# A first table of 17 certain tiles for a routed mixture of experts, run between the steps of the last batch

## The chip, the cores and the metric

The kernel runs on one core of one Trainium2 chip. The metric is the device time of one execution in microseconds. The engines are TensorE (PE in the rows; PEld is its weight load), VectorE (DVE), ScalarE (ACT), GpSimd (POOL) and SyncE (SP), which only issues transfers here. Each engine runs its instructions in the order written; semaphores tie them together.

## The reference

```python
x = x + layernorm(attention(layernorm(x), w_in, b_in, w_out, b_out))
x = x + layernorm(moe(layernorm(x), centroid, Wg, bg, W1, b1, W2, b2))

def attention(x, ...):            # x: 8 batches x 256 tokens x 128, 16 heads of 8
    q, k, v = split(x @ w_in.T + b_in)
    att = softmax(q k^T * scale)  # over m
    opt = einsum('blmh,blhd->blhd', att, v)   # v of the row itself
    return opt @ w_out.T + b_out

def moe(x, ...):                  # 2048 tokens, 8 experts, hidden 342
    dist = distance of each token to each centroid
    w, sel = top_k(dist, 2);  w = softmax(w)
    out = 0
    for e in range(8):
        h = silu(xs @ Wg[e] + bg[e]) * (xs @ W1[e] + b1[e])
        out += we[:, e:e+1] * (h @ W2[e] + b2[e])
```

The 2 x 2048 token and expert pairs are sorted by expert into tiles of 128 rows, and each tile runs through the three products of its expert alone.

## The kernel before, in words

**Attention.** A stage for each of the 8 batches (256 tokens, two row tiles) has 8 slots, one for each pair of head groups. In a slot TensorE makes scores into one of three pairs of PSUM banks (L356), VectorE takes row maxima (`row_max`, L714), and ScalarE the exponentials with their row sums (`exps`, L562). Row maxima run two slots ahead of the exponentials. Slots also carry the work that follows the attention of the batch before: `weight_values`, `transpose_opt`, `project_out`, `attn_stats`, `add_attn`, `mid_stats`, `norm_mid`, `transpose_x2`, `centroid_dots`, `route`, `pick_experts`, `positions`, `take_positions`. GpSimd computes the root of each layer norm (`ln_root`, L983), normalizes a later batch's input, and scatters the batch's normalized rows to the HBM tensor `xs`, where every expert has a region of its own (`send_rows`, L995, four scatters for a batch). The first of these scatters waits until all of `xs` has been filled with pad rows, one transfer of 9 MB that SP issues after the weights (`xs_clear`).

**Folded weights.** A layer-normalized row sums to zero, so its last element is minus the sum of the others. The kernel therefore subtracts the last row of each expert's Wg and W1 from the other 127 rows, and the free 128th row holds the bias. TensorE does this with a product by `drop` (L405), 16 of them with 342 columns: 4 in the first stage, through a PSUM bank that VectorE empties (`early_fold`, L792), and 12 after the last stage, which ScalarE empties (`late_folds`, L579).

**The end of the attention.** The last batch has no later stage to carry its steps. They run one after another after its last exponential, with the late folds between them. Then 12 dependent VectorE steps on one partition turn the experts' row counts into `table` (L871 to L895): for each of 39 tiles (`TILES` = 2 * 2048 / 128 + 7) its expert and its first row in `xs`.

**The expert tiles.** SP reads the table and loads tile after tile from `xs` into a ring of 8 buffers (`xt`, L298); a buffer is free when the scatter of its earlier tile has landed (`y_sent`). In step i TensorE makes the gate and up products of tile i (L495), transposes the rows of tile i + 2 (L488), transposes h of tile i - 1 (L503) and makes the second product of tile i - 2 (L512). ScalarE applies silu, empties the transposed rows and takes y; VectorE multiplies (`hidden`, L900) and empties h (`evacuate_hT`, L906); GpSimd scatters y to the HBM tensor `ys` (L1057). Before the first of these GpSimd computes all distances by a power (`dist`, L1052). At the end SP loads `ys` back in order, and the two parts of each token are mixed, normalized and added.

Of the kernel before, what the change touches and what calls it, by code (L numbers as in the profile page):

```python
# [11 lines left out]
def sandwich_layer(nc, x, w_qk, b_qk, w_v, b_v, w_o, b_o, cent, wg, bg, w1, b1, w2, b2, parts, head_rows,  # L12
# [9 lines left out]
    HC = 3  # L22
# [18 lines left out]
    TI = TILES + 1  # L41
# [3 lines left out]
    EARLY = 4  # L45

    ctx = ExitStack()
    with ctx:
# [26 lines left out]
        w_raw = sb("w_raw", [128, 2, E, H])  # L75
# [34 lines left out]
        end_at = sb("end_at", [1, E])  # L110
        tile_start_i = sb("tile_start_i", [1, E, TOK // 128], i32)
        tile_start = sb("tile_start", [1, E, TOK // 128])
        begun = sb("begun", [1, E, TOK // 128])
        tiles = sb("tiles", [1, E])
        low_i = sb("low_i", [1, E, E], i32)
        low = sb("low", [1, E, E])
        tiles_low = sb("tiles_low", [1, E, E])
        tiles_to = sb("tiles_to", [1, E])
        skip = sb("skip", [1, E])
        tile_no_i = sb("tile_no_i", [1, TI, E], i32)  # L120
        tile_no = sb("tile_no", [1, TI, E])
        past = sb("past", [1, TI, E])
        past_skip = sb("past_skip", [1, TI, E])
        tile_e = sb("tile_e", [1, TI])
        tile_row = sb("tile_row", [1, TI])
        tile_row0 = sb("tile_row0", [1, TI])
        table = sb("table", [1, 2, TI], i32)
# [34 lines left out]

        def pair_banks(n):

            return psum[:, 2 * n % SCORE_BANKS:2 * n % SCORE_BANKS + 2, :]
# [31 lines left out]
        fold_ps = sem("fold_ps")  # L197
        folded = sem("folded")
        folded_act = sem("folded_act")
# [32 lines left out]
        table_step = sem("table_step")  # L232
        table_ready = sem("table_ready")
# [28 lines left out]
        def _(sp):  # L262
# [21 lines left out]
            sp.dma_start(w2_sb[HP:HP + 1, :, 0, :], b2.rearrange("(a e) d -> a e d", a=1)).then_inc(w2_here, 16)  # L284
            with nc.allow_non_contiguous_dma("bias rows"):
# [5 lines left out]
            sp.wait_ge(rows_sent, 16 * 2 * NT)  # L291
            sp.wait_ge(table_ready, 1)
            for first in range(0, TI, 4):
                _, row = nc.values_load_multi_w_load_instructions(table[0:1, 1, first:first + 4],
                                                                  engines=[mybir.EngineType.SP], min_val=0, max_val=DUMMY)
                for i in range(first, min(first + 4, TILES)):
                    need(sp, y_sent[i % XBUF], 16 * (i // XBUF))
                    sp.dma_start(xt[:, i % XBUF, :], xs[bass.ds(row[i - first], 128), :]).then_inc(xt_in[i % XBUF], 16)  # L298
# [18 lines left out]
        def _(pe):  # L317
# [69 lines left out]
            def positions(b):  # L387
# [8 lines left out]
                if b == NB - 1:  # L396
                    for every in range(NT):
                        nc.tensor.matmul(bank_b[:, END:END + E], ones_b[:, :], both[:, every, :],
                                         start=(every == 0), stop=False)
                    last = nc.tensor.matmul(bank_b[:, END:END + E], ones_b[:, :], starts_b[:, :], start=False, stop=True)  # L400
                last.then_inc(pos_ps, 1)

            def fold(f, bank):

                nc.tensor.matmul(bank[:, 0:H], drop[:, :], w_raw[:, f % 2, f // 2, :], start=True, stop=True)\  # L405
                    .then_inc(fold_ps, 1)

            def early_fold(f):
                if f == 0:
                    pe.wait_ge(gu_here, 2 * 16)  # L410
                need(pe, folded, f)
                fold(f, bank_b)

            def late_folds(first, end):
                for f in range(first, end):
                    need(pe, folded_act, f - EARLY - SCORE_BANKS + 1)
                    fold(f, psum[:, (f - EARLY) % SCORE_BANKS, :])

            def slot(s, p):
# [49 lines left out]
            transpose_opt(NB - 1)  # L469
            pe.wait_ge(exp_done, NU * NB)  # L470
            late_folds(EARLY, EARLY + 1)
            project_out(NB - 1)
            late_folds(EARLY + 1, EARLY + 5)
            transpose_x2(NB - 1)
            late_folds(EARLY + 5, EARLY + 6)
            centroid_dots(NB - 1)
            late_folds(EARLY + 6, EARLY + 7)
# [647 lines left out]
```

## Time and profile before

| what | value |
|---|---|
| time, median of 3 runs | 349.14 us (348.93 to 350.5) |
| time of the profiled execution | 349.38 us |
| its span, first to last instruction | 347.6 us |
| busy: TensorE, weight load | 236.6 us, 170.7 us |
| busy: VectorE, ScalarE, GpSimd | 184.6 us, 197.9 us, 118.5 us |
| mean granted TensorE clock | 0.772 of full speed |

The profile comes from one execution. Times are microseconds from the start of the span. The busy time of an engine is an average over stages with different limits, so a change is judged in the stretch that it touches. "Idle before" is the time an engine stood still ahead of an instruction, with what ended it.

### The profile page before, as it was taken

The numbers are of one execution on the slowest core, as the hardware profiler recorded it, in microseconds if no ns is written. First come the engines' busy times: TensorE is split into PE (matmuls) and PEld (weight loads), VectorE is DVE, ScalarE is ACT, GpSimd is POOL, SyncE is SP. The second block draws the span as 40 slices with busy tenths as digits, with TensorE's granted clock in tenths as the row PEclk, the third lists the DMA queues.
The fourth block names the chain that finished last, engine by engine and source line by source line (L and its number), as shares of the span: only waits on it lengthen the run. The fifth ranks groups of instructions, "written<-read, shape, count | busy, mean of one in ns | idle before, by whom it ended". The sixth has DMA issues, their size and how long they took to land.

```text
span 347.6 us, 5545 instructions
## 1 busy us (share of the span) xinstructions
PE 236.6 (68%) x1475; PEld 170.7 (49%) x1475; DVE 184.6 (53%) x612; ACT 197.9 (57%) x742; POOL 118.5 (34%) x145
## 2 busy tenths in 40 slices
PE   2796575865858657786687643979999999992000
PEld 1554354543545445464365432658777777772000
DVE  4265496684966849658494440433343443432670
ACT  1398588696886968869685340323333343332471
POOL 4220013442334423351233340283334344343162
PEclk9996685676856758558565985898999999998555
DMA  5999995423100000000000002011121211201822
GB/s 129 330 284 275 276 274 140 94 1 11 25 1 31 2 8 25 2 31 0 15 19 17 17 31 63 2 36 46 51 61 48 60 50 55 62 17 37 215 60 61
DMA packets 45846, 25.75 MB, mean 74 GB/s; under 512 B 8621, under 2 KB 44648, under 8 KB 45816
## 3 DMA queue, kind: packets, MB, share of 16 engines
q1 hardware_dynamic: 43254, 21.12, 26.4%
q0 software_dynamic: 2272, 4.27, 3.8%
q8 instruction: 13, 0.21, 0.2%
q14 instruction: 17, 0.14, 0.1%
q10 hardware_dynamic: 290, 0.00, 0.0%
HBM read 10.81 MB, written 15.03 MB: 74 GB/s over the span
## 4 chain that ended last, share of the span: by engine, by line
PE 49%; DVE 21%; ACT 14%; issue 5%; DMA 5%; POOL 2%; SPq 1%; POOLq 0%; ACTq 0%
PE psum L495 14%; PE psum L356 11%; DVE neg_max L714 10%; ACT psum L562 10%; PE psum L512 7%; PE psum L503 4%; PE psum L321 2%; ACT q_head L552 2%; PE psum L341 2%; PE psum L332 2%; PE psum L383 2%; PE psum L488 2%; DVE moe L947 1%; PE psum L405 1%; DMA ys<-y_rows,xt 1%
## 5 line engine op out<-in xcount | busy, mean ns | idle before, releaser
L562 ACT ACTIVATE psum<-psum,neg_max 128x256 f32<-128x256 f32 x256 | 115.9, 469 | 26.5 <-DVE neg_max L714 26.4
L714 DVE TENSOR_REDUCE neg_max<-psum 128x2 f32<-128x512 f32 x128 | 80.8, 684 | 49.0 <-PE psum L356 49.0
L356 PE MATMUL psum<-k_all,q_head 32*128 32x256 f32 x512 | 68.0, 555 | 13.6 <-ACT psum L562 12.1
L495 PE MATMUL psum<-w_gu,xtT 128*128 x156 | 55.3, 478 | 4.6 <-DVE h_sb L900 3.2
L562 ACT ACTIVATION_READ_ACCUMULATOR psum<-psum,neg_max 128x1 f32 x256 | 58.4, 228 | 0.0
L356 PEld LDWEIGHTS psum<-k_all,q_head 32*128 32x128 f32 x512 | 41.2, 261 | 32.0 <-ACT psum L562 20.4
L900 DVE TENSOR_TENSOR h_sb<-psum,silu 128x342 f32<-128x342 f32 x39 | 20.1, 515 | 67.7 <-ACT silu L638 67.7
L1057 POOL DMA_INDIRECT ys<-y_rows,xt x39 | 38.0, 974 | 51.1 <-ACT y_rows L643 47.6
L995 POOL DMA_INDIRECT xs<-rows,pos_u x32 | 32.2, 1005 | 61.3 <-DVE pos_u L788 54.0
L638 ACT ACTIVATE silu<-psum 128x342 f32<-128x342 f32 x39 | 17.8, 457 | 44.0 <-PE psum L495 44.0
L495 PEld LDWEIGHTS psum<-w_gu,xtT 128*128 128x128 f32 x156 | 28.1, 201 | 15.2 <-issue 8.1
L512 PE MATMUL psum<-w_sb,hT 114*128 (+1 forms) x234 | 33.3, 279 | 0.6 <-ACT y_rows L643 0.6
L512 PEld LDWEIGHTS psum<-w_sb,hT 114*128 114x128 f32 (+1 forms) x234 | 29.8, 195 | 1.0 <-issue 1.0
L643 ACT ACTIVATE y_rows<-psum 128x128 f32<-128x128 f32 x39 | 10.8, 278 | 21.7 <-PE psum L512 21.7
L906 DVE COPY hT<-psum 114x384 f32<-114x384 f32 x39 | 21.4, 549 | 2.2 <-PE psum L503 2.2
L503 PE MATMUL psum<-ident,h_sb 128*114 128x128 f32 x117 | 19.6, 277 | 0.1
L983 POOL TENSOR_TENSOR rstd_attn<-var_eps_attn,rsqrt_pow 128x2 f32<-128x2 f32 x8 | 5.8, 726 | 37.5 <-DVE var_eps_attn L694 37.5
L488 PE MATMUL psum<-ident,xt 128*128 128x128 f32 x39 | 11.2, 288 | 10.6 <-DMA xt<-xs 10.2
L321 PE MATMUL psum<-ident,opt 128*128 128x128 f32 x16 | 5.5, 448 | 17.2 <-DVE opt L727 17.2
L503 PEld LDWEIGHTS psum<-ident,h_sb 128*114 128x114 f32 x117 | 14.0, 136 | 6.1 <-issue 0.6
L405 PE MATMUL psum<-w_raw,drop 128*128 128x342 f32 x32 | 13.6, 548 | 3.7 <-DVE w_gu L792 3.7
L633 ACT ACTIVATE xtT<-psum 127x128 f32<-127x128 f32 x39 | 10.6, 272 | 9.4 <-PE psum L488 9.4
(145 smaller groups left out, 310.6 us busy)
## 6 DMA issues: line engine op xcount, KB each, us to landing
xs<-pad_rows SPq DMA_DIRECT2D x1, 9042.0 KB, 39.6
xt<-xs SPq DMA_DIRECT2D x39, 66.0 KB, 1.8
y_in<-ys SPq DMA_DIRECT2D x8, 256.0 KB, 4.5
w_raw<-in_wg SPq DMA_DIRECT2D x1, 1368.0 KB, 7.2
w_raw<-in_w SPq DMA_DIRECT2D x1, 1368.0 KB, 10.4
w_sb<-in_w SPq DMA_DIRECT2D x1, 1368.0 KB
x_all<-in_x SPq DMA_DIRECT2D x8, 128.0 KB, 6.6
out<-out_sb SPq DMA_DIRECT2D x8, 128.0 KB, 1.9
```

The lines of the kernel that those rows point to most:

```text
L356: last = nc.tensor.matmul(pair_banks(n)[:, i, half * L:(half + 1) * L], q_head[group, s % 2, 2 * jp + half, t * 128:(t + 1) * 128], k_all[ ...
L488: nc.tensor.transpose(psum[:, 4, 0:128], xt[:, i % XBUF, 0:D], ident[:, :])\
L495: last = nc.tensor.matmul(bank_gu(i, m), xtT[:, i % 3, :], w_gu[:, m, bass.ds(e, 1), :], start=True, stop=True)
L503: last = nc.tensor.transpose(psum[0:HP, 5 + i % 2, c * 128:(c + 1) * 128], h_sb[:, i % 2, c * HP:(c + 1) * HP], ident[:, :])
L512: last = nc.tensor.matmul(psum[:, 7, 0:D], hT[0:k, i % 2, c, :], w2_sb[0:k, bass.ds(e, 1), c, :], start=(c == 0), stop=(c == HC - 1))
L562: last = nc.scalar.activation(scores, scores, ACT.Exp, bias=neg_max[:, s % 2, 2 * p + i, half:half + 1], accum_out=row_sum[:, s % 2, at:at ...
L638: nc.scalar.activation(silu[:, i % 2, :], psum[:, 2 * (i % 2), 0:H], ACT.Silu).then_inc(silu_done, 1)
L714: nc.vector.tensor_reduce(neg_max[:, s % 2, 2 * p + i, :], pair_banks(n)[:, i, :].rearrange("p (h m) -> p h m", h=2), AX.X, ALU.max, negat ...
L900: nc.vector.tensor_tensor(h_sb[:, i % 2, :], psum[:, 2 * (i % 2) + 1, 0:H], silu[:, i % 2, :], ALU.mult)\
L906: nc.vector.tensor_copy(hT[0:HP, i % 2, :, :], psum[0:HP, 5 + i % 2, 0:HC * 128].rearrange("p (c s) -> p c s", c=HC))\
L995: nc.gpsimd.indirect_dma_start(xs[:, :], bass.IndirectOffsetOnAxis(ap=pos_u[:, b, k, t:t + 1], axis=0), rows[:, T * b + t, k, :], None, bo ...
L1057: nc.gpsimd.indirect_dma_start(ys[:, :], bass.IndirectOffsetOnAxis(ap=xt[:, i % XBUF, D:D + 1].bitcast(u32), axis=0), y_rows[:, i % XBUF, ...
```

## The change

It does five things. (1) From the counts of the first six batches (`KNOWN`) a first table is made: 6 x 512 rows fill at least 17 whole tiles (`FIRST`) whatever the routing. `first_table` stands in VectorE's second slot of the last stage. A second table for the other 22 tiles (`REST`) is made from the final counts, less what was taken. (2) The tile loop starts right after the last exponential. Transposes of tiles 0 and 1 stand in the last stage; the last batch's steps are placed between tile steps 0 to 8 of each engine. (3) The folds move to GpSimd: the weights are loaded straight into `w_gu`, the last row of each expert's matrix is loaded into all 128 partitions of `w_drop`, and GpSimd subtracts, 6 folds in the first stage and 2 in each of the next five. These loads stand behind all of x and ahead of the pads. (4) GpSimd sends y of tiles 0 to 3, then the last batch's rows, then the other tiles; the power for the distances stands before the scatter of tile 14. (5) h's transpose has one PSUM bank instead of two, the second product another bank.

The core of the diff:

```diff
-    EARLY = 4
+    KNOWN = NB - 2
+    FIRST = -((E * 127 - 2 * L * KNOWN) // 128)
+    REST = TILES - FIRST
@@ sync
-            sp.dma_start(w_raw[:, 0, :, :], wg.rearrange("e d h -> d e h")).then_inc(gu_here, 16)
-            sp.dma_start(w_raw[:, 1, :, :], w1.rearrange("e d h -> d e h")).then_inc(gu_here, 16)
             for b in range(2, NB):
                 load_x(b)
+            sp.dma_start(w_gu[:, 0, :, :], wg.rearrange("e d h -> d e h")).then_inc(gu_here, 16)
+            sp.dma_start(w_gu[:, 1, :, :], w1.rearrange("e d h -> d e h")).then_inc(gu_here, 16)
+            for m, w in enumerate((wg, w1)):
+                sp.dma_start(w_drop[:, m, :, :], w[:, KEEP:D, :].rearrange("e a h -> a e h").to_broadcast([128, E, H]))\
+                    .then_inc(drop_here, 16)
             sp.wait_ge(pads_done, 2)
...
+            sp.wait_ge(table_a_ready, 1)
+            load_tiles(table_a, 0, FIRST, 16 * 2 * T * KNOWN)
+            sp.wait_ge(table_b_ready, 1)
+            load_tiles(table_b, FIRST, REST, 16 * 2 * NT)
@@ tensor
-                if b == 0:
-                    pe.wait_ge(folded, EARLY)
+                if b == KNOWN:
+                    pe.wait_ge(end_read, 1)
...
+                if b in (KNOWN - 1, NB - 1):
+                    for every in range(T * b + T):
+                        last = nc.tensor.matmul(bank_b[:, END:END + E], ones_b[:, :], both[:, every, :],
+                                                start=(every == 0), stop=(every == T * b + T - 1))
...
-                need(pe, hT_ready, i - 1)
+                need(pe, hT_ready, i)
...
-                    project_v(s)
-                if p == 7 and s >= 1:
-                    positions(s - 1)
-                if s == 0 and 3 <= p < 3 + EARLY:
-                    early_fold(p - 3)
+                    if s < NB - 1:
+                        project_v(s)
+                    else:
+                        transpose_xt(0)
+                        transpose_xt(1)
+                if p == 7:
+                    if s >= 1:
+                        positions(s - 1)
+                    if s == NB - 1:
+                        pe.wait_ge(xtT_ready, 2)
+                        project_v(s)
...
+            load_experts(table_a, 0, 0)
+            pe.wait_ge(exp_done, NU * NB)
             for i in range(TILES + 2):
+                if i % 4 == 2 and i + 2 < FIRST:
+                    load_experts(table_a, 0, i + 2)
+                if i == FIRST - 2:
+                    pe.wait_ge(table_b_ready, 1)
+                if i >= FIRST - 2 and (i + 2 - FIRST) % 4 == 0 and i + 2 < TILES:
+                    load_experts(table_b, FIRST, i + 2 - FIRST)
                 if i < TILES:
                     gate_up(i, experts[i])
+                if i == 0:
+                    transpose_opt(last_b)
                 if i + 2 < TILES:
                     transpose_xt(i + 2)
                 if 1 <= i <= TILES:
                     transpose_h(i - 1)
+                if i == 1:
+                    project_out(last_b)
                 if 2 <= i:
                     second_product(i - 2, experts[i - 2])
+                if i == 4:
+                    transpose_x2(last_b)
+                if i == 5:
+                    centroid_dots(last_b)
+                if i == 7:
+                    positions(last_b)
@@ scalar
+                if p == 6 and s == NB - 1:
+                    evacuate_xtT(0)
+                    evacuate_xtT(1)
...
             for i in range(TILES + 2):
                 if i < TILES:
                     gate_silu(i)
+                if i == 0:
+                    evacuate_optT(NB - 1)
...
+                if i == 4:
+                    evacuate_x2T(NB - 1)
@@ vector
+            def take_counts(b):
+                dve.wait_ge(pos_ps, b + 1)
+                to = seen if b < NB - 1 else ended
+                nc.vector.tensor_copy(to[:, :], bank_b[0:1, END:END + E]).then_inc(end_read, 1)
...
+                if p == 1 and s == NB - 1:
+                    first_table()
+                if p == 5 and s == NB - 1:
+                    second_table_base()
...
             for i in range(TILES + 1):
                 if i < TILES:
                     hidden(i)
                 if i >= 1:
                     evacuate_hT(i - 1)
                 if i == 1:
+                    attn_stats(last_b)
+                if i == 2:
+                    add_attn(last_b)
+                    mid_stats(last_b)
+                if i == 3:
+                    norm_mid(last_b)
+                if i == 5:
+                    route(last_b)
+                    pick_experts(last_b)
+                if i == 7:
+                    take_positions(last_b)
+                    take_counts(last_b)
+                if i == 8:
+                    second_table()
@@ gpsimd
-                if s >= 1:
+                if 1 <= s < NB:
                     send_rows(s - 1)
+                for f in range(folds_to(s - 1), folds_to(s)):
+                    fold(f)
+            def folds_to(s):
+                return 0 if s < 0 else min(6 + 2 * s, NF)
+            def fold(f):
+                if f == 0:
+                    pool.wait_ge(gu_here, 2 * 16)
+                    pool.wait_ge(drop_here, 2 * 16)
+                nc.gpsimd.tensor_tensor(w_gu[0:KEEP, f % 2, f // 2, :], w_gu[0:KEEP, f % 2, f // 2, :],
+                                        w_drop[0:KEEP, f % 2, f // 2, :], ALU.subtract).then_inc(folded, 1)
...
+            for i in range(4):
+                send_y(i)
+            send_rows(NB - 1)
+            for i in range(4, TILES):
+                if i == 14:
+                    pool.wait_ge(dist_step, 4)
+                    nc.gpsimd.tensor_tensor(dist[:, :, :], dist_sq[:, :, :],
+                                            root_pow[:, :].rearrange("p (t k) -> p t k", k=2), ALU.pow).then_inc(dist_ready, 1)
+                send_y(i)
```

`first_table` is 14 VectorE steps on one partition, built like the old table: which 128-row tiles are full (`full`, `whole`), their running sum over the experts cut at 17 (`taken_to`, `taken`), and for 20 tile numbers (`TA`) the expert (`tile_e_a`) and the first row (`tile_row_a`). `second_table` has 12 steps of its own for 24 tile numbers (`TB`), and `second_table_base` 3 that don't need the last counts.

## Rows read from the trace of the kernel before

**Rows 1.** Two stretches: length, busy time of each engine, clock, DMA share, GB/s

```profile
188.30:214.90 26.60, 13.68 (x92) 9.05 (x92) 7.83 (x42) 8.09 (x17) 9.17 (x11) 0.76 0.11 32
236.00:312.00 76.00, 73.22 (x440) 57.75 (x439) 30.37 (x62) 27.81 (x93) 30.27 (x32) 0.99 0.18 51
```

**Rows 2.** Timeline, attention's end, first gate product: start, length, [idle <-releaser]

```profile
186.62 0.25 ACT L562 ACTIVATION_READ_ACCUMULATOR psum<-psum,neg_max 128x1 f32 x1
...
214.91 2.64 PE L495 MATMUL psum<-w_gu,xtT 128*128 x4 [1.45 <-issue]
```

**Rows 3.** Timeline of TensorE and ScalarE in the first stage

```profile
27.75 0.84 PE L405 MATMUL psum<-w_raw,drop 128*128 128x342 f32 x2 [1.97 <-DVE w_gu L792]
...
37.61 0.45 ACT L562 ACTIVATE psum<-psum,neg_max 128x256 f32<-128x256 f32 x1 [2.55 <-DVE neg_max L714]
```

**Rows 4.** GB/s in 40 slices; pads' KB, us to landing; timeline of SP, GpSimd

```profile
GB/s 129 330 284 275 276 274 140 94 1 11 25 1 31 2 8 25 2 31 0 15 19 17 17 31 63 2 36 46 51 61 48 60 50 55 62 17 37 215 60 61
...
xs<-pad_rows SPq DMA_DIRECT2D x1, 9042.0 KB, 39.6
...
15.61 0.91 SPq L281 DMA_DIRECT2D xs<-pad_rows  x1
...
62.38 1.22 POOL L995 DMA_INDIRECT xs<-rows,pos_u  x1 [6.95 <-DVE pos_u L788]
...
69.93 0.73 POOL L983 TENSOR_TENSOR rstd_attn<-var_eps_attn,rsqrt_pow 128x2 f32<-128x2 f32 x1 [2.48 <-DVE var_eps_attn L694]
```

**Rows 5.** Groups of instructions: count | busy, mean ns | idle before

```profile
L1071 POOL TENSOR_TENSOR out_sb<-moe_n,x_all 128x512 f32<-128x512 f32 x4 | 5.1, 1265 | 3.1 <-ACT moe_n L670 3.1
```

**Rows 6.** Timeline: the table's first and last step; ScalarE, last stage

```profile
201.51 0.28 DVE L871 TENSOR_TENSOR begun<-end_at,tile_start 1x128 f32<-1x128 f32 x1
...
204.99 0.17 DVE L895 TENSOR_SCALAR table<-tile_row 1x40 int32<-1x40 f32 x1
...
180.46 0.45 ACT L562 ACTIVATE psum<-psum,neg_max 128x256 f32<-128x256 f32 x1 [0.41 <-DVE neg_max L714]
```

**Rows 7.** Timeline of TensorE after the attention: the last batch's products

```profile
188.34 0.69 PE L321 MATMUL psum<-ident,opt 128*128 128x128 f32 x2 [1.90 <-DVE opt L727]
...
189.96 0.64 PE L372 MATMUL psum<-wo_sb,optT 128*128 128x128 f32 x2
...
191.24 0.64 PE L373 MATMUL psum<-bo_sb,ident 128*128 128x128 f32 x2
...
197.75 0.61 PE L383 MATMUL psum<-cent_w,x2T 128*128 128x8 f32 x4
...
199.56 0.18 PE L392 MATMUL psum<-both,before_b 128*128 128x8 bf16 x1 [0.52 <-DVE both L778]
...
200.80 0.17 PE L400 MATMUL psum<-starts_b,ones_b 128*128 128x8 bf16 x1
```

**Rows 8.** Timeline of ScalarE: the second transposed tile

```profile
213.50 0.28 ACT L633 ACTIVATE xtT<-psum 127x128 f32<-127x128 f32 x1 [0.63 <-PE psum L488]
```

**Rows 9.** Timeline of GpSimd and TensorE around the ninth tile

```profile
223.47 5.47 POOL L1052 TENSOR_TENSOR dist<-dist_sq,root_pow 128x32 f32<-128x32 f32 x1 [16.36 <-DVE dist_sq L926]
...
229.13 1.04 POOL L1057 DMA_INDIRECT ys<-y_rows,xt  x1 [0.20 <-issue]
...
229.94 1.32 PE L495 MATMUL psum<-w_gu,xtT 128*128 x4
...
233.28 0.38 PE L488 MATMUL psum<-ident,xt 128*128 128x128 f32 x1 [2.02 <-DMA xt<-xs]
...
235.37 2.05 PE L495 MATMUL psum<-w_gu,xtT 128*128 x4
...
238.36 1.32 PE L495 MATMUL psum<-w_gu,xtT 128*128 x4
```

**Rows 10.** Timeline of GpSimd: the last batch's four scatters, first and last

```profile
202.22 1.07 POOL L995 DMA_INDIRECT xs<-rows,pos_u  x1 [4.99 <-DVE pos_u L788]
...
206.14 0.97 POOL L995 DMA_INDIRECT xs<-rows,pos_u  x1 [0.30 <-issue]
```

More of the change, by code:

```diff
@@ L108, in sandwich_layer @@
         spare = sb("spare", [128, 1])
[L110 to L114, printed above, removed]
+        MT = TOK // 128
+        seen = sb("seen", [1, E])
+        grid_i = sb("grid_i", [1, E, MT + 1], i32)
+        grid = sb("grid", [1, E, MT + 1])
+        full = sb("full", [1, E, MT])
+        whole = sb("whole", [1, E])
@@ L161, in sandwich_layer, with bank_xtT @@
         DOT, POS, END = 0, T * E, 2 * T * E
+        def bank_xtT(i):
+            return bank_a if i < 2 else psum[:, 4, :]
         def pair_banks(n):
@@ new lines, in positions, with bank_gu, transpose_xt, gate_up @@
+                last.then_inc(pos_ps, 1)
+            def bank_gu(i, m):
+                return psum[:, 2 * (i % 2) + m, 0:H]
+            def transpose_xt(i):
+                pe.wait_ge(xt_in[i % XBUF], 16 * (i // XBUF + 1))
+                need(pe, xtT_ready, i)
+                if i == 0:
+                    pe.wait_ge(opt_ready, NB - 1)
+                nc.tensor.transpose(bank_xtT(i)[:, 0:128], xt[:, i % XBUF, 0:D], ident[:, :])\
+                    .then_inc(xtT_ps, 1)
+            def gate_up(i, e):
+                pe.wait_ge(xtT_ready, i + 1)
+                need(pe, h_ready, i - 1)
+                for m in range(2):
+                    last = nc.tensor.matmul(bank_gu(i, m), xtT[:, i % 3, :], w_gu[:, m, bass.ds(e, 1), :],
+                                            start=True, stop=True)
+                last.then_inc(gu_ps, 1)
@@ new lines, in transpose_h, with second_product @@
+            def transpose_h(i):
+                pe.wait_ge(h_ready, i + 1)
+                need(pe, hT_ready, i)
+                for c in range(HC):
+                    last = nc.tensor.transpose(psum[0:HP, 5, c * 128:(c + 1) * 128],
+                                               h_sb[:, i % 2, c * HP:(c + 1) * HP], ident[:, :])
+                last.then_inc(hT_ps, 1)
+            def second_product(i, e):
+                pe.wait_ge(hT_ready, i + 1)
+                need(pe, y_ready, i)
+                for c in range(HC):
+                    k = HP + (c == 0)
+                    last = nc.tensor.matmul(bank_a[:, 0:D], hT[0:k, i % 2, c, :],
+                                            w2_sb[0:k, bass.ds(e, 1), c, :], start=(c == 0), stop=(c == HC - 1))
+                last.then_inc(y_ps, 1)
@@ L485, in transpose_xt @@
-            def transpose_xt(i):
-                pe.wait_ge(xt_in[i % XBUF], 16 * (i // XBUF + 1))
-                need(pe, xtT_ready, i)
-                nc.tensor.transpose(psum[:, 4, 0:128], xt[:, i % XBUF, 0:D], ident[:, :])\
-                    .then_inc(xtT_ps, 1)
-            def gate_up(i, e):
-                pe.wait_ge(xtT_ready, i + 1)
-                need(pe, h_ready, i - 1)
-                for m in range(2):
-                    last = nc.tensor.matmul(bank_gu(i, m), xtT[:, i % 3, :], w_gu[:, m, bass.ds(e, 1), :],
-                                            start=True, stop=True)
-                last.then_inc(gu_ps, 1)
@@ new lines, in _, with load_experts @@
+            experts = {}
+            def load_experts(table, first, at):
+                _, some = nc.values_load_multi_w_load_instructions(table[0:1, 0, at:at + 4], engines=[mybir.EngineType.PE],
+                                                                   min_val=0, max_val=E - 1)
+                for j, e in enumerate(some):
+                    experts[first + at + j] = e
+            load_experts(table_a, 0, 0)
+            pe.wait_ge(exp_done, NU * NB)
+            last_b = NB - 1
```

336 lines of the change are left out of this document (162 added, 174 removed).

## The prediction

> **What bounds the kernel now.** I read the page's slices first: the attention part ends near 187 us, the expert tiles fill about 215 to 312, and between them lies a stretch in which no engine is full. The table of stretches makes this exact: in the 26.6 us from 188.3 to 214.9 TensorE has 13.68 us of work at a granted clock of 0.76, while in the 76 us from 236 to 312 it is busy for 73.22 us at 0.99 [rows 1]. So the tiles are bound by TensorE, and the gap before them by a chain of small steps of the last batch: output projection, two layer norms, routing, positions, four scatters, the table, the first loads. The last exponential ends at 186.62 + 0.25 = 186.87 and the first gate product starts at 214.91, 28.04 us later [rows 2]. That is the prize: six batches fill 17 tiles for certain, and these need nothing of the last batch.
>
> In the tile stretch 31 tiles take 76.0 us, 2.45 us each [rows 1], so what the change inserts on TensorE there is paid in full, and what it inserts on VectorE is paid beyond about 1.3 us a tile (2.45 less 30.37 / 31 = 0.98 busy [rows 1]).
>
> **Part 1: where the tiles can start.** Five terms lie ahead of them.
>
> *Folds off TensorE and VectorE.* In the first batch the four early folds sit between score products: the second waits 1.97 us for VectorE to empty the first, and the exponentials at the batch's end wait 2.55 us for scores [rows 3]. Without them the first batch ends some 2.5 us or more earlier. I count this as nothing, because the next term sets the second batch's end whatever happens before it.
>
> *The two broadcast loads.* They put 2 x 128 x 8 x 342 x 4 bytes = 2.8 MB ahead of the 9.04 MB of pads in the same queue. The pads were issued at 15.61 and landed 39.6 us later, at 55.2, and GpSimd's first scatter, which needs them, began at 62.38 [rows 4]. The DMA moved 330 GB/s in the slice with most of the weights and about 275 with pads [rows 4]; no row has a load that reads one HBM row 128 times. At 330 or 275 the loads take 8.5 or 10.2 us; I take 9.3, so pads land at 64.5. Then GpSimd's order decides: four scatters (62.38 to 69.93 - 2.48 = 67.45, that is 5.07 us), two folds, then the root for the next batch's layer norm, which began at 69.93 before after an idle 2.48 us [rows 4]. A fold subtracts 342 columns; the nearest row is an addition of 512 columns at 1265 ns [rows 5], so 0.85 us by columns and 1.27 at most; I take 0.87. 64.5 + 0.2 to react (an estimate) + 5.1 + 1.75 = 71.55 against 69.93: 1.6 us late, and VectorE, which waits for this root with row maxima queued behind it, passes it on to ScalarE. In later batches the two folds (1.75 us, 2.5 at most) hide in that 2.48 us of idle time: nothing. The six folds of the first batch can start when the two loads have landed, some 20 us before the first scatter, and take 5.2 us: nothing too.
>
> *The first table.* Fourteen dependent VectorE steps are put behind a row maximum in the last batch's second slot. The present table runs from 201.51 to 204.99 + 0.17 = 205.16: 3.65 us for twelve steps, five of which handle 320 elements [rows 6]. Two steps more and half as many elements: I take 3.4, bounds 2.7 and 4.2. Nothing covers it: ScalarE there already waits 0.41 us for maxima [rows 6], and every later maximum moves with the table.
>
> *Two transposed tiles in ScalarE's order.* Between the last two pairs it empties two tiles; with the second transpose in between this cost 0.28 + 0.63 + 0.28 = 1.2 us [rows 8]. The twelve added count products and the copy of counts in the batch before: 0.5. TensorE has v's product and the register loads behind those copies: 0.5, between 0 and 1.4 (its idle time before the first gate product now is 1.45 [rows 2]).
>
> Sum: 1.6 + 3.4 + 1.2 + 0.5 + 0.5 = 7.2. The first gate product starts at 186.87 + 7.2 = 194.1 instead of 214.91: **20.8 us gained.**
>
> **Part 2: what the tiles take on.** The last batch's work now stands in TensorE's order between tiles: the transpose of opt (0.69), the output projection (189.96 to 191.88, 1.92 at a low clock; I take 1.5), the second transpose (0.45), dots (0.61) and positions with counts (199.56 to 200.97, 1.41, of which one product falls away: 1.3) [rows 7]. Sum 4.55, bounds 3.7 (all at full clock) and 5.2. One register load more: 0.4. On VectorE the pieces are under 1.5 us each, except the second table.
>
> *The stall that goes.* Today the distances' power holds GpSimd for 5.47 us before the first scatter to ys; the ring of eight tiles runs dry, TensorE waits 2.02 us for the ninth tile, and then works at half clock (its next gate product takes 2.05 us, not 1.32): two steps take 238.36 - 229.94 = 8.42 us instead of 4.9, a cost of 3.5 [rows 9]. The power moves behind the 14th scatter. GpSimd has some 1.1 us free per tile by then, so the scatter is about 4.3 us late. The ring bears 3.9: a tile's rows are ready 0.3 us after its step, eight tiles on the transpose wants them 3 x 2.45 + 1.3 - 0.3 = 8.35 us later, and scatter to usable tile takes 4.15 (229.13 to 233.28) plus 0.3 [rows 9]. So 0.5 remains. Net -3.0.
>
> *The stall that comes.* GpSimd sends tiles 0 to 3, then waits in order for the last batch's positions, which VectorE takes at step 7, and sends that batch's four scatters before tile 4. From the end of the positions' product to the first of the four: 202.22 - 200.97 = 1.25; the four: 206.14 + 0.97 + 0.3 - 202.22 = 5.2 [rows 10]; then 4.15 until tile 12, which takes tile 4's place, can be transposed: 10.6 us. TensorE has steps 8 and 9 and a gate product meanwhile: 2 x 2.45 + 1.3 = 6.2. It stands still for 4.4 us, and as in [rows 9] loses some 1.5 more at the lower clock: 5.9, bounds 3 and 8. The second table, 3.65 us on VectorE at step 8, would alone stop TensorE for about 1.4 us; it lies inside this stall, so it adds nothing. If the stall were gone, it would show.
>
> Sum of part 2: 4.55 + 0.4 - 3.0 + 5.9 + 0.3 for small waits of the chain = 8.15. After the last tile nothing changes.
>
> **Total.** The profiled execution took 349.38 us, 0.24 above the median of the runs. 349.38 - 20.8 + 8.15 = 336.7; against the median 336.5. I say 336.8.
>
> **Rivals.**
> *More gain.* ScalarE has maxima in hand when the table starts and VectorE catches up, or GpSimd's scatters come out in time for tile 12, because TensorE between tiles is slower than I count. Half of the table and two thirds of the stall less: 331. Against it: the 0.41 us wait in [rows 6], and the strict order on GpSimd.
>
> *The broadcast loads at half the weights' rate.* Nothing in the profile excludes it. They then take 18.6 us, the pads land 9.3 us later, and each of these is paid one for one through GpSimd's first scatter: 346. [...]
>
> *Slower: the broadcast loads crawl.* One mechanism, at the pads: it decides from a rate of about 129 GB/s for the two loads (21.7 us, 12.4 more than counted, which eats the gain); at a quarter of the weights' rate they take 37 us and the time is 336.8 + 28 = 365. For it: all 1024 pieces of a load read eight rows. Against it: the pads, a source repeated as often though in SBUF, run at the common 275 GB/s.
>
> **How the numbers follow.** My sum 0.67, more gain 0.14, half rate 0.10, crawl 0.06, anything else on the far side 0.03. Range 329 to 346: the lower end is the sum with table 2.7, chain 3.7, stall 3 and the first term at zero (about 330), the upper end the half rate. Half a per cent, 1.75 us, is what measurement of this kernel can tell from no change: faster 0.89, same 0.04, slower 0.07.
>
> **What would show it.** First gate product near 194; pads landing near 64.5 and GpSimd's first xs scatter right behind them; a wait of ScalarE for maxima of about 3 us in the last batch; TensorE idle 4 to 5 us before tile 12's transpose, its releaser the load of xt; no wait of 2 us at tile 8. Wrong if pads land after 70, if GpSimd's folds take well over 1.2 us and delay the roots in every batch, or if TensorE waits for the second table's tiles at step 15.

## The result

The changed kernel takes 338.44 us (median of 4 runs, 335.5 to 340.22) against 349.03 us (4 runs, 347.3 to 350.5): a ratio of 0.9674, 95% interval 0.9624 to 0.9724. The forecast was 336.8. The profiled execution took 338.38 us with a span of 336.6 us.

Three moments in the trace split the span: the root of the sixth batch's attention norm on GpSimd, the first gate product and the last. The changed kernel, then the kernel before in brackets: root 158.14 (155.87), first gate product 193.63 (214.91), last 298.83 (310.62), end of the span 336.6 (347.6). So the tiles start 21.3 us earlier, their stretch is 9.5 us longer (105.2 against 95.7), and the rest is 0.8 us longer: -21.3 + 9.5 + 0.8 = -11.0, which is 338.38 less 349.38. The roots and the last gate products in the timelines, first of the changed kernel and then of the kernel before (the first gate products stand below and in [rows 2]):

```profile
158.14 0.72 POOL L1068 TENSOR_TENSOR rstd_attn<-var_eps_attn,rsqrt_pow 128x2 f32<-128x2 f32 x1
...
298.83 1.32 PE L456 MATMUL psum<-w_gu,xtT 128*128 x4
```

```profile
155.87 0.72 POOL L983 TENSOR_TENSOR rstd_attn<-var_eps_attn,rsqrt_pow 128x2 f32<-128x2 f32 x1 [1.89 <-DVE var_eps_attn L694]
...
310.62 1.32 PE L495 MATMUL psum<-w_gu,xtT 128*128 x4
```

**The front of the kernel.** First SyncE's queue and GpSimd in the timeline of the changed kernel (start, length, engine, line, [idle before <- what ended it]), between them the row of the pads among the DMA issues (KB, us to landing); they answer to [rows 4].

```profile
11.19 2.82 SPq L309 DMA_DIRECT2D w_drop<-in_wg  x1
14.04 4.01 SPq L309 DMA_DIRECT2D w_drop<-in_w  x1
18.10 3.20 SPq L312 DMA_DIRECT2D xs<-pad_rows  x1
...
xs<-pad_rows SPq DMA_DIRECT2D x1, 9042.0 KB, 46.3
...
29.74 5.23 POOL L1119 TENSOR_TENSOR w_gu<-w_gu,w_drop 127x342 f32<-127x342 f32 x6 [3.94 <-DMA w_drop<-in_w]
45.46 0.73 POOL L1068 TENSOR_TENSOR rstd_attn<-var_eps_attn,rsqrt_pow 128x2 f32<-128x2 f32 x1 [10.48 <-DVE var_eps_attn L725]
65.49 1.22 POOL L1080 DMA_INDIRECT xs<-rows,pos_u  x1 [12.89 <-issue]
...
70.56 1.78 POOL L1119 TENSOR_TENSOR w_gu<-w_gu,w_drop 127x342 f32<-127x342 f32 x2
72.29 0.74 POOL L1068 TENSOR_TENSOR rstd_attn<-var_eps_attn,rsqrt_pow 128x2 f32<-128x2 f32 x1
```

VectorE's step that the second batch's root needs, in the same timeline, and the first batch's root in the kernel before:

```profile
66.83 0.17 DVE L725 TENSOR_SCALAR var_eps_attn<-mean_var_attn 128x2 f32<-128x2 f32 x1
```

```profile
48.29 0.73 POOL L983 TENSOR_TENSOR rstd_attn<-var_eps_attn,rsqrt_pow 128x2 f32<-128x2 f32 x1 [22.94 <-DVE var_eps_attn L694]
```

The pads are issued at 18.10 and land 46.3 us later, at 64.4; before they landed at 55.2 [rows 4], 9.2 us earlier. The scatter now begins after 12.89 us in which GpSimd waited for nothing that the profile names; before, its wait ended with the positions of VectorE [rows 4]. The pads have taken their place, and they are 14% of the chain that ended last, where the kernel before has none of them. The first batch's root is 2.8 us earlier (45.46; before 48.29), the second batch's 2.4 us later (72.29 against 69.93 [rows 4]). So the folds do shorten the first stage: ScalarE's wait of 2.55 us for maxima near its end [rows 3] is 0.47 (the loads of x, which now stand ahead of the weights, were not tried alone). What comes behind takes that and more. VectorE was done with what the second batch's root needs at 67.00; the root starts 5.2 us later because the scatters hold GpSimd until 70.55 (3.5 us) and the two folds behind them until 72.29 (another 1.7).

**The last batch.** VectorE and ScalarE around the first table, and ScalarE's two transposed tiles (they answer to [rows 6, 8]):

```profile
176.00 2.48 DVE L745 TENSOR_REDUCE neg_max<-psum 128x2 f32<-128x512 f32 x4 [2.80 <-PE psum L395]
178.40 0.27 DVE L830 TENSOR_TENSOR full<-seen,grid 1x128 f32<-1x128 f32 x1
...
181.52 0.17 DVE L858 TENSOR_SCALAR table_a<-tile_row_a 1x20 int32<-1x20 f32 x1
...
183.19 0.45 ACT L600 ACTIVATE psum<-psum,neg_max 128x256 f32<-128x256 f32 x1 [2.71 <-DVE neg_max L745]
185.91 0.45 ACT L600 ACTIVATE psum<-psum,neg_max 128x256 f32<-128x256 f32 x1 [0.78 <-DVE neg_max L745]
...
190.92 0.28 ACT L617 ACTIVATE xtT<-psum 127x128 f32<-127x128 f32 x1 [0.63 <-PE psum L449]
...
192.80 0.22 ACT L600 ACTIVATION_READ_ACCUMULATOR psum<-psum,neg_max 128x1 f32 x1
```

The table takes 178.40 to 181.69, 3.3 us. ScalarE then stands still for 2.71 us for maxima, where it waited 0.41 before [rows 6]. VectorE itself had stood still for 2.80 us just ahead of the row maximum that the table follows: there was room for the table, one step earlier.

**The tiles.** TensorE around tile 12, GpSimd's order there, and the clock in a window behind the standstill (length, busy time of PE, PEld, DVE, ACT, POOL, clock, DMA share, GB/s); they answer to [rows 9, 10]:

```profile
193.63 2.64 PE L456 MATMUL psum<-w_gu,xtT 128*128 x4 [0.78 <-ACT psum L600]
...
221.80 1.41 PE L456 MATMUL psum<-w_gu,xtT 128*128 x4 [0.55 <-issue]
...
227.23 0.48 PE L449 MATMUL psum<-ident,xt 128*128 128x128 f32 x1 [4.01 <-DMA xt<-xs]
229.42 2.49 PE L456 MATMUL psum<-w_gu,xtT 128*128 x4
...
233.59 1.32 PE L456 MATMUL psum<-w_gu,xtT 128*128 x4
...
256.05 0.33 PE L449 MATMUL psum<-ident,xt 128*128 128x128 f32 x1 [0.88 <-DMA xt<-xs]
```

```profile
210.93 0.97 POOL L1124 DMA_INDIRECT ys<-y_rows,xt  x1 [0.32 <-issue]
217.88 0.97 POOL L1080 DMA_INDIRECT xs<-rows,pos_u  x1 [5.99 <-DVE pos_u L819]
...
221.72 0.97 POOL L1080 DMA_INDIRECT xs<-rows,pos_u  x1 [0.30 <-ACT y_rows L627]
222.99 0.97 POOL L1124 DMA_INDIRECT ys<-y_rows,xt  x1 [0.30 <-issue]
```

```profile
229.40:232.00 2.60, 2.60 (x8) 1.56 (x7) 0.00 (x0) 0.33 (x2) 0.97 (x1) 0.50 0.11 27
```

GpSimd sends tile 3's rows at 210.93, stands still 5.99 us for the last batch's positions, sends four scatters, and tile 4's rows leave at 222.99. Tile 12 needs their buffer: TensorE stands still for 4.01 us, then works at a granted clock of 0.50 (the lower level, 1.2 GHz), and its gate product takes 2.49 us instead of 1.32. Two steps take 233.59 - 221.80 = 11.79 us instead of 4.9. Near 256 a smaller wait of 0.88 us remains, behind the distances' power.

### The profile page after: what moved, and what is told of

Its sections match the earlier page's. It is cut to its first block, busy times and chain, and to the rows that moved or that the text cites. A ratio compares the mean times of both kernels' runs of the same rounds, so it can differ in the third digit from the quotient of the medians.

```text
span 336.6 us, 5547 instructions
## 1 busy us (share of the span) xinstructions
PE 229.0 (68%) x1454; PEld 166.8 (50%) x1454; DVE 185.3 (55%) x626; ACT 192.6 (57%) x730; POOL 132.3 (39%) x163
## 4 chain that ended last, share of the span: by engine, by line
PE 37%; DMA 20%; DVE 13%; ACT 13%; SPq 5%; issue 5%; POOL 3%; POOLq 0%
DMA xs<-pad_rows 14%; PE psum L456 12%; ACT psum L600 9%; PE psum L395 7%; PE psum L473 6%; DVE neg_max L745 5%; PE psum L464 3%; DMA ys<-y_rows,xt 3%; SPq L309 2%; DMA xt<-xs 2%; PE psum L360 2%; DMA y_in<-ys 2%; PE psum L380 2%; PE psum L422 2%; PE psum L449 1%
## 5 line engine op out<-in xcount | busy, mean ns | idle before, releaser
L745 DVE TENSOR_REDUCE neg_max<-psum 128x2 f32<-128x512 f32 x128 | 80.6, 682 | 46.5 <-PE psum L395 46.3
L395 PE MATMUL psum<-k_all,q_head 32*128 32x256 f32 x512 | 73.1, 573 | 17.6 <-ACT psum L600 16.0
L395 PEld LDWEIGHTS psum<-k_all,q_head 32*128 32x128 f32 x512 | 45.0, 270 | 36.5 <-ACT psum L600 25.2
L600 ACT ACTIVATION_READ_ACCUMULATOR psum<-psum,neg_max 128x1 f32 x256 | 59.3, 232 | 0.0
L1119 POOL TENSOR_TENSOR w_gu<-w_gu,w_drop 127x342 f32<-127x342 f32 x16 | 14.2, 921 | 4.0 <-DMA w_drop<-in_w 3.9
L590 ACT ACTIVATE q_head<-psum,q_scale 128x256 f32<-128x256 f32 x32 | 15.1, 523 | 0.0
## 6 DMA issues: line engine op xcount, KB each, us to landing
xs<-pad_rows SPq DMA_DIRECT2D x1, 9042.0 KB, 46.3
```

The costliest lines, as they stand in the source:

```text
L395: last = nc.tensor.matmul(pair_banks(n)[:, i, half * L:(half + 1) * L], q_head[group, s % 2, 2 * jp + half, t * 128:(t + 1) * 128], k_all[ ...
L590: nc.scalar.activation(q_head[:, b % 2, j, :], bank_a[:, 0:L], ACT.Copy, scale=q_scale[:, j:j + 1])\
L600: last = nc.scalar.activation(scores, scores, ACT.Exp, bias=neg_max[:, s % 2, 2 * p + i, half:half + 1], accum_out=row_sum[:, s % 2, at:at ...
L745: nc.vector.tensor_reduce(neg_max[:, s % 2, 2 * p + i, :], pair_banks(n)[:, i, :].rearrange("p (h m) -> p h m", h=2), AX.X, ALU.max, negat ...
```

## The experiments

Each of the first four edits the changed kernel in one respect (the fourth in two that belong together), timed four times beside a kernel before of 350.2 us (7 runs); the changed kernel's ratio of 0.9674 would be 338.8 there, and differences are taken between ratios, times 350. The fifth edits the kernel before, and the last two combine; these three stand beside 350.34 us (15 runs) with 10, 6 and 6 runs.

**The table one step earlier.**

```diff
+                if p == 0 and s == NB - 1:
+                    first_table()
...
-                if p == 1 and s == NB - 1:
-                    first_table()
```

> The first table stands one slot earlier, ahead of the row maximum for which VectorE stood idle 2.80 us waiting for scores; nothing else changes. Theory (the 3.3 us of the first table are paid in full where it stands, because every later row maximum moves with it): 2.8 of 3.4 us vanish, 335.6 us against the changed kernel's 338.4, and ScalarE's waits of 2.71 and 0.78 us for maxima in the last stage go to under 0.8 in sum. Rival (ScalarE or TensorE bounds that stage and the table's waits only replace others): within 0.7 us of 338.4.

Measured: 335.73 us, ratio 0.9586 (0.9519 to 0.9654), 3.1 us less than the changed kernel, with intervals that leave 0.1 to 6. The trace is sharper. In the timeline of this kernel the row maximum follows the table without idle time:

```profile
174.60 0.27 DVE L830 TENSOR_TENSOR full<-seen,grid 1x128 f32<-1x128 f32 x1
...
177.72 0.39 DVE L858 TENSOR_SCALAR table_a<-tile_row_a 1x20 int32<-1x20 f32 x1
177.80 2.47 DVE L745 TENSOR_REDUCE neg_max<-psum 128x2 f32<-128x512 f32 x4
...
178.51 0.45 ACT L600 ACTIVATE psum<-psum,neg_max 128x256 f32<-128x256 f32 x1 [1.75 <-DVE neg_max L745]
184.95 0.45 ACT L600 ACTIVATE psum<-psum,neg_max 128x256 f32<-128x256 f32 x1 [0.78 <-DVE neg_max L745]
```

The wait of 2.71 us is gone; the wait ahead of it grew from 1.45 to 1.75. From the sixth batch's root to the first gate product it takes 33.06 us instead of 35.49: the table's place costs 2.4 us. The root itself is 1.5 us later in this execution (159.61 against 158.14), ahead of anything that the edit touches, so the two spans show less of the gain than this stretch. In its new place the same 14 steps cost almost nothing: before, it was 31.0 us from that root to the last exponential (155.87 to 186.87 [rows 2]), and 31.0 + 1.2 for the two transposed tiles + 0.6 to the first gate product leave 0.3 of 33.06 for the table and the added count products together.

**The last rows' scatters between other scatters.**

```diff
-            for i in range(4):
+            for i in range(6):
                 send_y(i)
-            send_rows(NB - 1)
-            for i in range(4, TILES):
+            for j in range(4):
+                send_last_row(j)
+                send_y(6 + j)
+            for i in range(10, TILES):
```

`send_last_row(j)` is one of the four scatters of `send_rows`.

> GpSimd's order alone changes: tiles 0 to 5 are scattered before it waits for the last batch's positions, and the four scatters of that batch's rows alternate with those of tiles 6 to 9. Theory (the 4.01 us in which TensorE waits for tile 12, and the half clock after it, come from four row scatters put in one block ahead of tile 4): the wait goes, 6 to 7 us less, 332 us. Rival (the second table's 3.3 us on VectorE stop TensorE at the same place anyway): a stall of 1.4 us or more stays near step 9 or 10, with a slow clock behind it, and the gain is 3 us or less.

Measured: 330.12 us, ratio 0.9436 (0.9373 to 0.9499), 8.3 us less. In its timeline of TensorE there is no standstill at tile 12; the step with the second table is slightly longer, and the wait behind the distances' power stays:

```profile
221.20 1.41 PE L456 MATMUL psum<-w_gu,xtT 128*128 x4 [0.55 <-issue]
...
223.03 0.51 PE L464 MATMUL psum<-ident,h_sb 128*114 128x128 f32 x3 [0.32 <-DVE hT L909]
...
224.18 1.32 PE L456 MATMUL psum<-w_gu,xtT 128*128 x4
226.44 1.32 PE L456 MATMUL psum<-w_gu,xtT 128*128 x4
...
249.00 0.33 PE L449 MATMUL psum<-ident,xt 128*128 128x128 f32 x1 [0.99 <-DMA xt<-xs]
```

The stretch of the tiles is 97.31 us (194.43 to 291.74) instead of 105.20. Of these 7.9 us, 6.6 lie in the two steps at tile 12 (5.24 here, 11.79 there). About one more lies at the start: from the first to the third gate product it takes 5.72 us here and 6.79 in the changed kernel, because the clock comes back sooner (the second gate product takes 1.48 us instead of 2.48). This is no gain of the edit as far as the traces tell: without the edit the same stretch takes 6.13 to 6.87, and 6.30 in a later kernel that has it. The second table is now uncovered: the step from 221.20 to 224.18 takes 2.98 us, with TensorE waiting for VectorE's copy of h, where another that starts with a product of 1.41 us takes 2.36 (210.04 to 212.40), so 0.6 us.

**Twelve tile buffers.** One line, `XBUF = 12` for `XBUF = 8`; GpSimd's order stays.

> The ring of tiles has 12 buffers instead of 8, so tile 12 takes the buffer of tile 0, whose scatter is long done; GpSimd's order stays as it is. Theory: no wait for xt at tile 12, and none near tile 22 behind the power of the distances, about 7 to 8 us less, 331 us. Rival (the scatters themselves are late and delay more than the ring): TensorE still waits, for rows of the second table's tiles or in ScalarE's y, and less than half of that is gained.

Measured: 329.64 us, ratio 0.9435 (0.9377 to 0.9494), 8.4 us less. TensorE in its timeline has no wait for a load at either place:

```profile
221.47 1.41 PE L456 MATMUL psum<-w_gu,xtT 128*128 x4 [0.55 <-issue]
222.72 0.27 PE L449 MATMUL psum<-ident,xt 128*128 128x128 f32 x1
224.30 1.32 PE L456 MATMUL psum<-w_gu,xtT 128*128 x4
...
247.90 0.27 PE L449 MATMUL psum<-ident,xt 128*128 128x128 f32 x1
```

The tiles take 96.36 us. Two quite different edits, the order on GpSimd and the number of buffers, remove the same stall; so it is the ring that runs dry behind GpSimd's order, and not the second table or the last batch's positions, which both kernels keep. The larger ring also removes the wait near 256.

**The pads ahead of the broadcast loads.** The loads move behind the pads, and the folds into the second to sixth stage, ahead of the rows' scatters.

```diff
+            sp.wait_ge(pads_done, 2)
+            sp.dma_start(xs[:, :].rearrange("(n p) r -> p n r", p=128),
+                         pad_rows[:, :].unsqueeze(1).to_broadcast([128, ROWS // 128, ROW])).then_inc(xs_clear, 16)
             for m, w in enumerate((wg, w1)):
                 sp.dma_start(w_drop[:, m, :, :], w[:, KEEP:D, :].rearrange("e a h -> a e h").to_broadcast([128, E, H]))\
                     .then_inc(drop_here, 16)
-            sp.wait_ge(pads_done, 2)
-            sp.dma_start(xs[:, :].rearrange("(n p) r -> p n r", p=128),
-                         pad_rows[:, :].unsqueeze(1).to_broadcast([128, ROWS // 128, ROW])).then_inc(xs_clear, 16)
...
+                for f in range(folds_to(s - 1), folds_to(s)):
+                    fold(f)
                 if 1 <= s < NB:
                     send_rows(s - 1)
-                for f in range(folds_to(s - 1), folds_to(s)):
-                    fold(f)
...
-                return 0 if s < 0 else min(6 + 2 * s, NF)
+                return 0 if s < 2 else min(4 + 3 * (s - 2), NF)
```

> The two broadcast loads stand behind the pads instead of ahead of them, and the 16 folds run in stages 2 to 6, ahead of each stage's row scatters, where GpSimd has 6.8 us idle. Theory (the pads, 9 us later than before, hold GpSimd's first scatter, and with it the root of the second batch, and so eat what the first stage gained by losing its folds): pads land near 55, the second batch's root for the layer norm starts near 67 instead of 72.29, and the time falls by about 5 us to 333.4. Rival (stages are bound elsewhere and take up the 2.4 us delay): less than 1.5 us.

Measured: 331.01 us, ratio 0.9462 (0.9413 to 0.9511), 7.4 us less, more than the 5 expected. SyncE and GpSimd in its timeline:

```profile
11.20 3.45 SPq L309 DMA_DIRECT2D xs<-pad_rows  x1
...
59.51 1.22 POOL L1080 DMA_INDIRECT xs<-rows,pos_u  x1 [6.95 <-DVE pos_u L819]
...
67.05 0.72 POOL L1068 TENSOR_TENSOR rstd_attn<-var_eps_attn,rsqrt_pow 128x2 f32<-128x2 f32 x1 [2.48 <-DVE var_eps_attn L725]
```

The pads land at 58.0 (11.20 + 46.8), not near 55 as expected: 2.8 us later than in the kernel before, though no more stands ahead of them; why is not shown. It is early enough, and the first scatter waits for the positions again. The second batch's root is at 67.05: 5.2 us earlier than in the changed kernel and 2.9 earlier than in the kernel before. So the edit gives back the delay of 2.4 us, and it uncovers the 2.8 us by which the folds had shortened the first stage. The edit has two halves that were not run apart: by the changed kernel's trace 3.5 of the 5.2 us belong to the pads and 1.7 to the two folds that no longer stand between the scatters and the root. The first gate product is 5.4 us earlier (188.21). The tile stretch is 1.9 us shorter (103.30), and 1.6 of that is the clock behind the standstill: it is the same 4.01 us at tile 12, but the gate product behind it takes 1.68 us instead of 2.49, and the next follows it 2.6 us later instead of 4.2.

**The folds alone.** The kernel before, with its folds replaced by the two broadcast loads (ahead of the pads) and GpSimd's subtractions; no first table, no tile inside the last batch's chain.

```diff
-            sp.dma_start(w_raw[:, 0, :, :], wg.rearrange("e d h -> d e h")).then_inc(gu_here, 16)
-            sp.dma_start(w_raw[:, 1, :, :], w1.rearrange("e d h -> d e h")).then_inc(gu_here, 16)
...
+            sp.dma_start(w_gu[:, 0, :, :], wg.rearrange("e d h -> d e h")).then_inc(gu_here, 16)
+            sp.dma_start(w_gu[:, 1, :, :], w1.rearrange("e d h -> d e h")).then_inc(gu_here, 16)
+            for m, w in enumerate((wg, w1)):
+                sp.dma_start(w_drop[:, m, :, :], w[:, KEEP:D, :].rearrange("e a h -> a e h").to_broadcast([128, E, H]))\
+                    .then_inc(drop_here, 16)
...
-                if s == 0 and 3 <= p < 3 + EARLY:
-                    early_fold(p - 3)
...
+                for f in range(folds_to(s - 1), folds_to(s)):
+                    fold(f)
```

> The kernel before with one part of the change alone: the sixteen folds on GpSimd (six in the first stage, two in each of the next five, behind the rows' scatters), the two broadcast loads ahead of the pads, and no first table and no tile inside the last batch's chain. Theory: this part alone gains nothing and costs a little. The shorter first stage (2.8 us at the first attention root in the trace after) is hidden behind the pads, which land some 2 us later, and the folds behind the first scatters hold the second batch's root: the root of the second batch comes at about 72.3 instead of 69.93, every later stage moves with it, and the time is 351 to 353, about 2 us over the kernel before (ratio 1.003 to 1.009). Rival: the folds taken off TensorE, ScalarE and VectorE shorten the stages, and the part alone gives 2 to 4 us (346 to 348, ratio 0.99); the whole change's gain would then be partly the folds'.

Measured: 352.29 us, ratio 1.0054 (1.0021 to 1.0086): this part, in the place that the change gives it, costs 1.9 us (0.7 to 3.0). In its timeline of GpSimd the same two rows stand as in the changed kernel:

```profile
66.07 1.22 POOL L957 DMA_INDIRECT xs<-rows,pos_u  x1 [14.08 <-issue]
...
72.86 0.74 POOL L945 TENSOR_TENSOR rstd_attn<-var_eps_attn,rsqrt_pow 128x2 f32<-128x2 f32 x1
```

The rival, that work taken off three engines must gain, falls: the stages after the second keep their length (from the second to the sixth root 85.6 us here, 85.9 before).

**All three edits together, with eight and with twelve buffers.** No new edit.

> The changed kernel with three edits together: the first table ahead of the last batch's first row maxima, the four scatters of the last rows between outputs six to nine, and the pads issued ahead of the broadcast loads with the folds in stages two to six ahead of the scatters. Theory: the three costs lie one behind another on one path, so the gains add: 338.4 less 3 (measured ratio 0.9586 against 0.9674), less 8 (0.9436), less 7.5 (0.9462), so 319 to 323, ratio 0.912 to 0.924; in the trace the first gate product starts at about 185 to 187 and the last about 98 us later. Rival: the costs overlap (an earlier first table meets the last but one batch's scatters, or tiles that start earlier wait longer for the last rows in the ring), and the sum falls short by 4 us or more: 325 to 329.

> The same three edits and a ring of twelve tile buffers instead of eight. Theory: with the scatters spread between the outputs, the ring of eight costs only the wait of 1 us behind the multiplication of dist, which the larger ring takes away: 1 us less than with eight, 318 to 322. Rival: what the spread scatters still cost at the second table is hidden already and the two times agree within 0.5 us; or the spread order is itself the dearer one and twelve buffers gain 3 us or more.

Measured: 323.21 us with eight buffers, ratio 0.9229 (0.9194 to 0.9265), and 321.55 us with twelve, 0.9174 (0.9139 to 0.9209). The gains add: 3.1 + 8.3 + 7.4 = 18.8 us off 338.8 makes 320.0, against 323.21 measured, at the upper edge of what was expected; each of these ratios has an interval of 1.2 to 2.4 us either way, so a real loss of 3 us in the combination is not shown. Part of it has a name in the traces: the 7.4 us include the 1.6 of clock behind the standstill, which the spread scatters take away altogether, so they can't be gained twice. Twelve buffers give 1.7 us more (1 expected), with intervals that overlap. The wait at the distances' power is in the timeline of the kernel with eight and has no counterpart with twelve:

```profile
240.44 0.33 PE L449 MATMUL psum<-ident,xt 128*128 128x128 f32 x1 [0.96 <-DMA xt<-xs]
```

And the chain that ended last, by engine, first of the changed kernel and then of the kernel with all edits and twelve buffers:

```profile
PE 37%; DMA 20%; DVE 13%; ACT 13%; SPq 5%; issue 5%; POOL 3%; POOLq 0%
```

```profile
PE 53%; ACT 19%; DVE 17%; issue 4%; DMA 3%; POOL 1%; SPq 0%; POOLq 0%; DVEq 0%; ACTq 0%
```

Of the DMA share of 20%, 14% is the pads, which are no longer in the chain.

The table puts all traces side by side (us; the root is that of the sixth batch's attention norm). Every edit moves the column that it was meant for, and the last column is the same within 0.8 us throughout.

| kernel | sixth root | root to first gate product | first to last gate product | to the end |
|---|---|---|---|---|
| before | 155.87 | 59.04 | 95.71 | 37.0 |
| changed | 158.14 | 35.49 | 105.20 | 37.8 |
| table earlier | 159.61 | 33.06 | 105.29 | 37.1 |
| scatters between | 158.90 | 35.53 | 97.31 | 37.2 |
| twelve buffers | 158.70 | 35.60 | 96.36 | 37.0 |
| pads first | 152.67 | 35.54 | 103.30 | 37.1 |
| folds alone | 158.44 | 59.89 | 95.62 | 37.7 |
| all three | 152.57 | 32.94 | 97.73 | 37.2 |
| all, twelve buffers | 153.16 | 33.09 | 96.60 | 37.2 |

## Why the prediction was right

The time, 338.44 against 336.8, lies in the range and within 0.5% of the forecast, and both parts of the sum hold: 21.3 us gained at the start (20.8 predicted), 9.5 lost in the tiles (8.15). The mechanisms are the ones that were predicted, but that the sum comes so near is in part luck: terms that are 1 to 1.6 us off in either direction cancel, and small losses that it doesn't have take up the rest. The terms one by one:

- **Folds off TensorE and VectorE, counted as nothing:** right, and for the reason given. They shorten the first stage by 2.8 us, and the pads, with two folds behind the scatters, hide it; with the pads first it shows.
- **The broadcast loads:** 9.3 us on the queue predicted; the pads are 9.2 later, and 8.6 lie between the landing of the last plain weights and of the last broadcast load. That both are so near is partly chance, since in the pads-first kernel, with nothing more ahead of them than before, they still land 2.8 us later. The root was 2.4 us late, not 1.6. The step that was mis-sized is the reaction between the pads' landing and the first scatter, taken as 0.2: it is 65.49 - 64.4 = 1.1. The scatters and folds behind it take what was counted (5.07 and 1.78), and in the later stages the folds are hidden (1.00 us of idle time is left ahead of the third to the fifth root).
- **The first table:** 3.3 us long (3.4 predicted), but it costs 2.4 on the path, by the table of moments. "Nothing covers it" was too strict: ScalarE and VectorE make up part of it. The two transposed tiles cost 0.30 + 0.63 + 0.28 = 1.2, as predicted, and from the last exponential to the first gate product it is 193.63 - 193.02 = 0.6 (0.5 predicted). Summed at the sixth root: 2.3 + 2.4 + 1.2 + 0.3 + 0.6 = 6.8 us against 7.2, since the table was counted 1.0 too dear and the root 0.7 too cheap.
- **The last batch's products between tiles:** 4.55 + 0.4 + 0.3 predicted. The stretch with twelve buffers has no stall; it is 96.36 - (95.71 - 3.5) = 4.15 us longer than that of the kernel before without its stall, and this includes 0.5 for the second table. These terms were some 1.6 us too large.
- **The stall that goes:** the wait of 2.02 us at tile 8 [rows 9] is gone. Behind the power 1.1 us remains (0.5 predicted): the step there takes 3.36 us, with 0.88 of idle time, where it takes 2.26 with twelve buffers.
- **The stall that comes:** the standstill was 4.01 us (4.4 predicted), but it cost 11.79 - 4.9 = 6.9 us (5.9 predicted), because the clock stayed low for longer: the gate product behind the standstill and the next one were 233.59 - 229.42 = 4.2 us apart instead of 2.45. The mis-sized term is "some 1.5 more at the lower clock". Another 1.0 us is in no term: the first two tile steps are 0.66 us longer than with twelve buffers, at the lower clock, and the step with the last positions 0.33.
- **The second table, if the stall were gone:** 1.4 us predicted; it shows with 0.5 to 0.6 us in the two kernels without the stall. It has 13 steps, not 12, and takes 3.3 us on VectorE (3.65 assumed).
- **"After the last tile nothing changes":** this execution has 0.8 us more there, but the other kernels with the same code have 37.0 to 37.2 like the kernel before. It goes with the reads of `ys` in that execution (5.0 us to landing, 4.6 to 4.9 in the four others of the changed kernel with one edit): ScalarE's three waits for them add up to 7.8 us, 7.1 to 7.2 in those four. The change doesn't touch them.

Three readings in the working were slightly off and change nothing: four of the old table's steps, not five, handle 320 elements; 2.45 less 0.98 is about 1.5, not 1.3; and the six folds of the first batch start 35.8 us ahead of the first scatter (29.74, 65.49), not some 20.

Of the rivals, the crawl and the half rate fall with the pads' landing time, and with the loads' own. Among the DMA issues of the changed kernel (KB, us to landing):

```profile
w_gu<-in_wg SPq DMA_DIRECT2D x1, 1368.0 KB, 7.2
w_gu<-in_w SPq DMA_DIRECT2D x1, 1368.0 KB, 10.5
w_drop<-in_wg SPq DMA_DIRECT2D x1, 1368.0 KB, 14.0
w_drop<-in_w SPq DMA_DIRECT2D x1, 1368.0 KB, 15.6
```

Issued at 10.05, 10.56, 11.19 and 14.04, they land at 17.2, 21.1, 25.2 and 29.6. So the two broadcast loads land 4.1 and 4.4 us behind the load ahead of them, where the second plain load of the same size takes 3.8. The Trainium skill (DMA: Bandwidth & Descriptors, section "Latency and other measured facts") reports copies whose rate halves when the partitions' rows lie 4 MiB apart instead of 512 KiB, and calls its explanation an inference. That is another pattern; in these loads 128 partitions read the same eight rows of each matrix, and no halving is seen. "More gain" did not come either, although one of its two mechanisms did in part: 0.9 of the table's 3.3 us was made up.

## What to carry to other kernels

A load put ahead of another in the same queue is priced at the first reader of the second one: 9 us of queue, with two folds behind that reader, became 2.4 us late and hid another 2.8 us, and exchanging the loads and moving the folds gave back both. A chain of small steps belongs ahead of an instruction that waits anyway, not behind it: the same 14 steps cost 2.4 us on one side of a row maximum and almost nothing on the other. When late data are sent in order on the queue that also frees a ring, count the ring's depth against the whole wait; spreading four scatters or adding four buffers gave the same 8 us, and all of it together made the kernel 8.3% faster than before, where the change alone gave 3.3%.

## What was not expected of the hardware

GpSimd's first scatter, when it waits for the pads, starts 1.05 to 1.13 us after the landing that the profile gives for them, in all five kernels in which they come last (65.49 after 64.4, 66.07 after 64.97, and three more); the landing is known to 0.1 us. What lies in that microsecond the profile doesn't name.

After a standstill of the same 4.01 us at the same tile, TensorE's granted clock stayed at 0.50 for different lengths: in the changed kernel over the whole window from 229.40 to 232.00 (shown above), in the kernel with the pads first it was already 0.84 on the mean in the window behind it:

```profile
223.50:226.00 2.50, 2.50 (x15) 1.92 (x14) 0.22 (x1) 0.90 (x3) 0.97 (x1) 0.84 0.12 25
```

The same wait so costs 5 to 7 us. What decides the moment stays open.
